# Table one-hots for ten edge columns at once in 16-bit operands, values on the lane side, root product in fp32 beside the sort

## The edit

- The one-hots of the first table are made for ten columns in one instruction, with the column innermost, and all operands in fp16. Before, they were single-column instructions against a scalar per lane.
- The three values now multiply the lane one-hot (128 wide) in place of the tile one-hot (190 wide); three matmuls of 190 columns take the place of one of 380 and one of 190. The matmul operands are read with a step of ten elements (20 bytes).
- The cell one-hots stay one instruction per column, with 20 buffers.
- The root product is one plain fp32 product. W_root stays in its own buffer, and relation 0 is loaded at the start. Six of the ten blocks (before: two) are computed ahead of the columns, beside the scans; the node norms are computed earlier. The other four go in halves between pairs of groups of ten columns.
- The loops over columns are written out in place of hardware loops on blocks.
- The control table is computed during the columns and not behind them. The relation and block one-hots have fp16 operands.
- The second table's one-hots are made for two columns at once.

```diff
-    EARLY = 2
-    COLS = ET // (NB - EARLY)
-    assert COLS * (NB - EARLY) == ET
+    EARLY = 6
+    K = 10
+    GROUPS = ET // K
+    assert GROUPS * K == ET and GROUPS == 4 * (NB - EARLY)
...
+        def root_bank(b):
+            return psT[1] if b < EARLY and b % 2 == 0 else psY[0]
...
+            act.wait_ge(s_iota, 1)
+            nc.scalar.copy(iota_g[:, :, :], iota_i[0:EP, 0:R].unsqueeze(2).broadcast_to((EP, R, ET))
+                           ).then_inc(s_iotas, 1)
...
             def relation_onehot():
-                step(V.tensor_tensor(hot[:, 0:R, :], rel_f[:, :].unsqueeze(1).broadcast_to((EP, R, ET)),
-                                     iota_f[0:EP, 0:R].unsqueeze(2).broadcast_to((EP, R, ET)), ALU.is_equal))
+                dve.wait_ge(s_iotas, 1)
+                step(V.tensor_tensor(hot[:, 0:R, :], rel_h[:, :].unsqueeze(1).broadcast_to((EP, R, ET)),
+                                     iota_g[:, :, :], ALU.is_equal))
...
-            def onehots(c, u):
-                def col(a):
-                    return a[:, bass.ds(c, 1)]
-                V.tensor_scalar(oh_lo1[u][:, :], iota_h[0:EP, 0:P], col(lo_f[:, 0, :]), None, ALU.is_equal)
+            def row_onehots(g):
+                cs, u = slice(g * K, (g + 1) * K), g % 2
+                if g >= 2:
+                    dve.wait_ge(s_tab, (g - 1) * K)
+                if g:
+                    dve.wait_ge(s_rowhot, g)
+                V.tensor_tensor(oh_lo1[:, :, :], iota_k[:, 0:P, :],
+                                lo_f[:, 0, cs].unsqueeze(1).broadcast_to((EP, P, K)),
+                                ALU.is_equal).then_inc(s_lohot, 1)
+                V.tensor_tensor(oh_hi1[u][:, :, :], iota_k[:, :, :],
+                                hi_f[:, 0, cs].unsqueeze(1).broadcast_to((EP, MSG_TILES, K)), ALU.is_equal)
+                dve.wait_ge(s_lohot, g + 1)
                 for n in range(3):
-                    V.tensor_scalar(oh_m1[u][:, n, :], iota_h[0:EP, 0:MSG_TILES], col(hi_f[:, 0, :]),
-                                    col(row_v[:, n, :]), ALU.is_equal, ALU.mult)
-                V.tensor_scalar(oh_c[u][:, :], iota_h[0:EP, :], col(cell_f[:, :]), None,
-                                ALU.is_equal).then_inc(s_hot, 1)
-            AHEAD = 3
-            for c in range(AHEAD):
-                onehots(c, c)
+                    last = V.tensor_tensor(oh_v1[u][:, n, :, :], oh_lo1[:, :, :],
+                                           row_v[:, n, cs].unsqueeze(1).broadcast_to((EP, P, K)), ALU.mult)
+                last.then_inc(s_rowhot, 1)
+                for c in range(g * K, (g + 1) * K):
+                    V.tensor_scalar(oh_c[c % (2 * K)][:, :], iota_h[0:EP, :], cell_f[:, c:c + 1], None,
+                                    ALU.is_equal).then_inc(s_hot, 1)
+            dve.wait_ge(s_iotas, 2)
+            for g in range(2):
+                row_onehots(g)
...
+            def dst_onehots(t, c, u):
+                cs = bass.ds(c, 2)
+                if not (isinstance(t, int) and t == 0):
+                    dve.wait_ge(s_hot2, t)
+                V.tensor_tensor(oh_hi2[:, :, :], iota_2[:, :, :],
+                                hi_f[:, 1, cs].unsqueeze(1).broadcast_to((EP, AGG_TILES, 2)),
+                                ALU.is_equal).then_inc(s_hi2, 1)
+                V.tensor_tensor(oh_lo2[u][:, :, :], iota_2[:, 0:P, :],
+                                lo_f[:, 1, cs].unsqueeze(1).broadcast_to((EP, P, 2)), ALU.is_equal)
+                dve.wait_ge(s_hi2, t + 1)
+                V.tensor_tensor(oh_m2[u][:, :, :, :],
+                                oh_hi2[:, :, :].unsqueeze(1).broadcast_to((EP, 2, AGG_TILES, 2)),
+                                edge_v[:, :, cs].unsqueeze(2).broadcast_to((EP, 2, AGG_TILES, 2)),
+                                ALU.mult).then_inc(s_hot2, 1)
...
+            for g in range(2, GROUPS):
+                row_onehots(g)
+                if g == GROUPS - 3:
+                    control_table()
...
+            def root_transpose(b):
+                pe.wait_ge(s_h, b + 1)
+                if b:
+                    pe.wait_ge(s_dhi, b)
+                transpose_block(rows[0][0:ND, :], 0)
+            def root_half(b, h):
+                if h == 0:
+                    pe.wait_ge(s_dhi, b + 1)
+                    if b >= EARLY:
+                        pe.wait_ge(s_dev, b)
+                    elif b >= 2:
+                        pe.wait_ge(s_dev, b - 1)
+                bank = root_bank(b)
+                for c in range(KC):
+                    last = mm(bank[0:ND, h * BANK:h * BANK + HALF], h_t[b % 2][:, c, 0:ND],
+                              wroot[:, c, h * HALF:(h + 1) * HALF], start=(c == 0), stop=(c == KC - 1))
+                if h == 1:
+                    last.then_inc(s_dprod, 1)
+            def move_group(g):
+                u = g % 2
+                pe.wait_ge(s_rowhot, g + 1)
+                pe.wait_ge(s_hotd, g + 1)
+                for i in range(K):
+                    pe.wait_ge(s_hot, g * K + i + 1)
+                    start = g == 0 and i == 0
+                    for n, at in enumerate((0, MSG_TILES, BANK)):
+                        mm(psT[1][:, at:at + MSG_TILES], oh_v1[u][:, n, :, i], oh_hi1[u][:, :, i], start=start and n != 1,
+                           stop=False, skip_group_check=True)
+                    mm(psY[1][:, 0:NB * R], oh_d[u][:, i, :], oh_c[(g * K + i) % (2 * K)][:, :], start=start,
+                       stop=False, skip_group_check=True).then_inc(s_tab, 1)
+            root_transpose(0)
+            pe.wait_ge(s_rootw, 16)
             for b in range(EARLY):
-                pe.wait_ge(s_h, b + 1)
-                transpose_block(rows[0][0:ND, :], 0)
-                pe.wait_ge(s_dlo, b + 1)
+                if b == EARLY - 1:
+                    tile_owners()
+                root_half(b, 0)
+                root_transpose(b + 1)
+                root_half(b, 1)
                 if b == 0:
-                    pe.wait_ge(s_wlo, 2)
-                else:
-                    pe.wait_ge(s_dev, b)
-                product(b, ND, static_w(0, 0), static_w(0, 1), psT[1]).then_inc(s_dprod, 1)
-            pe.wait_ge(s_sm_in, 3)
-            mm(psY[0][:, 64:64 + TW], masks[:, 0, :], cmpt[:, 0, :], start=True, stop=True).then_inc(s_sm, 1)
-            mm(psY[0][:, BANK:BANK + TW], masks[:, 1, :], cmpt[:, 1, :], start=True, stop=True).then_inc(s_sm, 1)
-            mm(psY[1][:, BANK:BANK + TW], masks[:, 2, :], cmpt[:, 0, :], start=True, stop=True).then_inc(s_sm, 1)
-            mm(psY[1][:, BANK + TW:BANK + TW + 1], masks[:, 1, :], ncol[:, 2:3], start=True,
-               stop=True).then_inc(s_sm, 1)
-            mm(psY[1][0:1, BANK + TW + 1:BANK + TW + 2], mcol[0:G, 5:6], ncol[:, 2:3], start=True,
-               stop=True).then_inc(s_sm, 1)
-            mm(psY[1][0:1, BANK + TW + 2:BANK + TW + 2 + NB], ncol[:, 2:3], upto[:, :], start=True,
-               stop=True).then_inc(s_sm, 1)
-            def move(k, i, start):
-                pe.wait_ge(s_hot, k * COLS + (i + 1))
-                u = i % DEEP
-                if u == 0:
-                    pe.wait_ge(s_hotd, 2 * k + (i // DEEP + 1))
-                mm(psT[1][:, 0:2 * MSG_TILES], oh_lo1[u][:, :],
-                   oh_m1[u][:, 0:2, :].rearrange("p v t -> p (v t)"), start=start, stop=False, skip_group_check=True)
-                mm(psT[1][:, BANK:BANK + MSG_TILES], oh_lo1[u][:, :], oh_m1[u][:, 2, :], start=start, stop=False,
-                   skip_group_check=True)
-                mm(psY[1][:, 0:NB * R], oh_d[:, i // DEEP, u, :], oh_c[u][:, :], start=start,
-                   stop=False, skip_group_check=True).then_inc(s_tab, 1)
-            def root_block(b, peeled):
-                pe.wait_ge(s_h, b + 1)
-                pe.wait_ge(s_dlo, b)
-                transpose_block(rows[0][0:ND, :], 0)
-                for i in range(COLS):
-                    move(b - EARLY, i, peeled and i == 0)
-                    if i == 6:
-                        if peeled:
-                            pe.wait_ge(s_sums, 1)
-                        pe.wait_ge(s_dlo, b + 1)
-                        pe.wait_ge(s_dev, b)
-                        product(0, ND, static_w(0, 0), static_w(0, 1), psY[0], (0,))
-                    if i == 12:
-                        product(0, ND, static_w(0, 0), static_w(0, 1), psY[0], (1,)).then_inc(s_dprod, 1)
+                    group_places()
+            pe.wait_ge(s_sums, 1)
             pe.wait_ge(s_dev, EARLY)
-            root_block(EARLY, True)
-            with pe.Fori(EARLY + 1, NB) as b:
-                root_block(b, False)
-            def dst_move(c, u, start, stop):
-                pe.wait_ge(s_hot2, c + 1)
-                mm(psT[1][:, 0:2 * AGG_TILES], oh_lo2[u][:, :],
-                   oh_m2[u][:, :, :].rearrange("p v t -> p (v t)"), start=start, stop=stop,
-                   skip_group_check=True).then_inc(s_tab2, 1)
```

(121 more changed lines are left out.)

167 lines of the change are left out of this document (78 added, 89 removed).

## What the kernel has to compute

```python
h = jnp.maximum(_layernorm(x, axis=-1), 0.0)
seg = edge_type * n + dst
agg = segment_sum(h[src], seg)                    # per (relation, node)
cnt = segment_sum(ones, seg)
mean = agg / maximum(cnt, 1.0)
h1 = einsum('rni,rio->no', mean, W_rel) + h @ W_root + b_rgcn
xw = h1 @ W_gcn
dinv = rsqrt(segment_sum(ones, dst) + 1.0)
out = segment_sum(xw[src] * (dinv[src] * dinv[dst])[:, None], dst) + xw * (dinv * dinv)[:, None]
return x + out + b_gcn
```

## Baseline

| what | us |
|---|---|
| time before, median of 3 | 1823.05 (1820.82 to 1824.36) |
| the profiled execution, time / its span | 1822.74 / 1820.9 |
| busy in the span: TensorE / VectorE / ScalarE / GpSimd | 1580.6 / 1252.4 / 508.4 / 930.9 |
| scans and small products until the first one-hot | 0 to 103 |
| the 160 columns of the first table, with eight root blocks | 103 to 313 |
| unpacking and start of the tiles | 313 to 340 |
| granted clock, mean of the span | 0.953 |

### Its profile

One profiled execution on the slowest core, in us unless ns is written; L12 is line 12 of the kernel. 1 busy time (PEld: TensorE's weight loads), 2 busy tenths in 40 slices (PEclk: granted clock), 3 DMA queues, 4 the chain that ended last, 5 costly groups with the idle time before them and its releaser, 6 DMA issues.

```text
span 1820.9 us, 35510 instructions
## 1 busy us (share of the span) xinstructions
PE 1580.6 (87%) x8826; PEld 1380.7 (76%) x8827; DVE 1252.4 (69%) x2978; ACT 508.4 (28%) x587; POOL 930.9 (51%) x739
## 2 busy tenths in 40 slices
PE   0277777599999999999999999999999987899998
PEld 0255545599899898988989999989999887855554
DVE  9999999666766766776766655645555541278887
ACT  3034343123223322322322423323323221100000
POOL 2121111466656655665665576656656650077765
PEclk9978887799999999999999999999999997999999
DMA  6210110577787787787688778787787864188997
GB/s 158 89 40 26 34 33 17 172 213 197 189 236 187 188 246 182 183 237 201 183 220 207 195 220 223 197 243 193 214 224 199 232 148 110 60 296 303 310 311 265
DMA packets 99639, 336.10 MB, mean 185 GB/s; under 512 B 16859, under 2 KB 18770, under 8 KB 99608
## 3 DMA queue, kind: packets, MB, share of 16 engines
q0 software_dynamic: 58976, 225.82, 47.5%
q1 hardware_dynamic: 37813, 105.94, 17.6%
q10 hardware_dynamic: 2819, 4.01, 0.7%
HBM read 265.92 MB, written 69.79 MB: 184 GB/s over the span
## 4 chain that ended last, share of the span: by engine, by line
PE 28%; DMA 27%; DVE 19%; issue 14%; POOL 7%; DVEq 2%; ACT 1%; POOLq 0%; SPq 0%; ACTq 0%
DMA node_sums<-y_out,sum_row 13%; DMA h_gathered_too<-h_rows,idx_src 11%; PE psY L1235 6%; PE psY L1090 5%; PE psY L1092 5%; PE psY L1091 5%; POOL node_sums L439 4%; DVE oh_m L857 3%; PE psT L1235 3%; PE psT L1177 3%; POOL h_gathered L426 2%; DMA w_raw<-xw_rows,idx_xw 2%; DVE oh_m L877 2%; DVE oh_c L859 1%; DVE w_ring L706 1%
## 5 line engine op out<-in xcount | busy, mean ns | idle before, releaser
L1090 PE MATMUL psY<-w_ring,a_hi 128*128 (+1 forms) x1848 | 654.8, 354 | 8.9 <-DVE a_lo L732 7.8
L1092 PE MATMUL psY<-w_ring,a_lo 128*128 (+1 forms) x1848 | 628.9, 340 | 0.0
L1091 PE MATMUL psY<-w_ring,a_hi 128*128 (+1 forms) x1848 | 628.8, 340 | 0.0
L439 POOL DMA_INDIRECT node_sums<-y_out,sum_row x136 | 270.6, 1990 | 315.8 <-DMA node_sums<-y_out,sum_row 136.0
L1090 PEld LDWEIGHTS psY<-w_ring,a_hi 128*128 128x128 f32 (+1 forms) x1848 | 356.9, 193 | 12.4 <-DVE a_lo L732 10.8
L1091 PEld LDWEIGHTS psY<-w_ring,a_hi 128*128 128x128 f32 (+1 forms) x1848 | 355.2, 192 | 0.0
L1092 PEld LDWEIGHTS psY<-w_ring,a_lo 128*128 128x128 f32 (+1 forms) x1848 | 353.7, 191 | 0.0
L611 ACT ACTIVATE y_out<-psY,invbuf 128x768 f32<-128x768 f32 x136 | 122.6, 901 | 626.1 <-PE psY L1092 571.7
L979 DVE TENSOR_TENSOR a_lo<-psT,a_hi 128x768 fp32r<-128x768 f32 x137 | 131.0, 956 | 182.2 <-ACT a_hi L595 181.2
L1177 PE MATMUL psT<-same_dst,h_gathered 128*128 128x128 f32 x1644 | 217.5, 284 | 38.0 <-DVE same_dst L955 20.0
L1177 PEld LDWEIGHTS psT<-same_dst,h_gathered 128*128 128x128 f32 x1644 | 204.3, 197 | 52.8 <-issue 33.6
(11 more groups left out here) (216 smaller groups left out, 1500.6 us busy)
## 6 DMA issues: line engine op xcount, KB each, us to landing
w_raw<-in_L_gnn_W_rel_dram SPq DMA_DIRECT2D x34, 2304.0 KB, 14.6
x_nodes<-in_x_dram SPq DMA_DIRECT2D x1, 3360.0 KB
h_rows<-h_gathered ACTq DMA_DIRECT2D x10, 336.0 KB
node_sums<-acc SPq DMA_DIRECT2D x10, 336.0 KB
xw_rows<-acc SPq DMA_DIRECT2D x10, 336.0 KB
out_dram<-acc SPq DMA_DIRECT2D x10, 336.0 KB
acc<-node_sums SPq DMA_DIRECT2D x4, 672.0 KB
w_raw<-xw_rows,idx_xw POOLq DMA_INDIRECT x162, 4.6
```

Source lines behind the costliest of these rows:

```text
L439: nc.gpsimd.indirect_dma_start(sum_dram, bass.IndirectOffsetOnAxis(sum_row[u][:, 0:1], 0), ysb[u][:, :], None, compute_op=ALU.add).then_in ...
L1090: mm(o, hi, w_hi(c, h), start=(c == 0), stop=False)
L1091: mm(o, hi, w_lo(c, h), start=False, stop=False)
L1092: last = mm(o, lo, w_hi(c, h), start=False, stop=(c == KC - 1))
```

## On the chip

New time over old: 1.021, so slower.

The changed kernel takes 1860.7 us (median of 4 runs, 1857.03 to 1864.03), the kernel before 1821.93 us on the same chip (4 runs, 1817.56 to 1824.36). The ratio is 1.021, 95% interval 1.0188 to 1.0232: it became slower, where 1742 us had been forecast. The profiled execution has a span of 1855.2 us, 34.3 us over that of before.

A forecast was written before the change was run, and what follows sets the result against it. The prediction took VectorE to bound the kernel from 103 to 313 us. Columns ending at about 230 us rather than 313, and the 3 us control table off, made 1823 less 80: 1742 us forecast, range 1712 to 1785.

The forecast's parts named there:

- VectorE bounds the columns before, and the batched one-hots free it: First table's columns, 103 to 313 us: VectorE sets the pace; ten columns' one-hots fall from 11 us to 6.3.
- A stepped operand read at half rate, 137 us for eight pairs of groups: TensorE in the columns: 20-byte steps may halve the stepped operand's rate, about 17 us a pair in place of 12.5.
- The low clock: TensorE in the columns: 100 us for eight pairs assumed full clock; a low clock entered only with fourfold stepped reads.
- The adverse case of the forecast: Columns: stepped reads cost TensorE four times, clock low; 27 us a pair, end from 330 us, kernel 1840; slower 0.05.
- The work ahead of the columns: Before the columns: six root blocks, some 8.5 us each, fit the stretch to 103 us but run to 105 to 120.
- The control table off the path, 3 us: At the columns' end: the control table comes off as well, saving 3 us.
- The tiles, within 10 us either way: Tiles behind the columns: bound by TensorE and transfers, so two-column one-hots change little, within 10 us.

## Review

### Why the prediction was wrong

**The main cause.** TensorE's three matmuls per edge column read their moving operand, the tile one-hots, with a step of 20 bytes, at 1.77 ns per element in place of 0.45. A column of the first table costs it 1.17 to 1.29 us and no longer 0.40, so that TensorE and no longer VectorE (1.10 us a column) sets the pace, and the 160 columns end at 363.0 us where they ended at 314.3. With only these one-hots stored contiguously and all else as changed, the columns end at 242.3 us and the kernel takes 1749.06 us, 0.958 of before; as changed it takes 1860.7, 1.021 of before. The layout turns a gain of 4% into a loss of 2%. Without the step the forecast comes out nearly as stated: 242.3 us for the columns where 230 (210 to 260) had been forecast, and 79 us less than before where 81 had been forecast.

**VectorE bounds the columns before, and the batched one-hots free it: right.** It was full for 26.00 of 26.00 us before, and takes 12.53 of 30.00 after. Ten columns of one-hots were forecast at 6.3 us in place of 11. The first two groups of the changed kernel, for which VectorE waits for nobody, took 6.17 us each from start to start (107.78, 113.95, 120.12). With contiguous tile one-hots VectorE bounds the columns again, at 7.17 us a group (171.23 to 178.40), as the instruction of the tile one-hots takes 2.13 us there and not 1.14.

**A stepped operand read at half rate, 137 us for eight pairs of groups: the step that failed.** The forecast took TensorE at 12.5 us for a pair of groups (twenty columns and half a root block). It did name the stepped read, but sized it at twice the time of a contiguous one at most, 17 us a pair, with no row of the old trace to price it, and left the range at columns done by 260 us. The measured factor is 4 (0.337 us against 0.08 to 0.09), and a pair takes 30.7 us (two pairs from 179.94 to 241.29 us, from root half to root half). The adverse case of the forecast had just this, four times the time at a low clock, and gave 27 us a pair, the columns done at 330 us or later and 1840 us; it came out at 363 us and 1861. It was the right mechanism, with a chance of 0.05 for a slower kernel, which was far too small. Its 27 us hold nothing for the clock either, which has some 3 us of the 30.7 (below). The rule that would have warned of it is the one on 16-byte lines in the Trainium skill (SBUF — State Buffer, on cachelines): a step of 20 bytes puts each read on a new line. It speaks of a penalty without a figure; measured was 1.77 ns a read in place of 0.45.

**The low clock: a companion, a small part of the time.** The granted clock fell to a mean of 0.61, most of the time at the lower of its two levels (1.2 and 2.4 GHz), a few columns after the stepped matmuls began, and TensorE's records were full all the while. It does not slow the stepped matmuls (1.01 us for three at the high clock, 1.03 at the low). It adds 0.09 us to the cell matmul and 1 us to a half root block (4.7 to 5.0 us against 3.87), together some 3 us of a pair's 30.7. Read contiguously, the same work had 0.93.

**The stepped load of weights: harmless here.** With the tile one-hots contiguous it takes 138 ns, and 98 with the weights contiguous too, but it overlaps the matmuls, which stay at 245 ns; with the lane one-hots contiguous and the tile one-hots stepped the kernel took 1869.47 us, no better than changed.

**The work ahead of the columns: right in kind, late in time.** Six root blocks in fp32 do run beside the scans, TensorE busy 47.40 of 55 us where it had 20.55 of 58. But the first one-hot came at 107.8 us, against 102.9 before. Five instructions of a sum by halves on VectorE, in the scans, took 11.04 us and not 4.23 while GpSimd added biases beside them. TensorE stood idle for 9.0 us before 107.9 us, waiting for VectorE's comparison of the tile starts, since their small products stand ahead of the last early root block in its order; then the first half of that block took 7.07 us at a granted clock of 0.56, against 3.87 for the second half. The first column's matmul began at 123 us, after the last early root block (105 to 120 had been forecast).

**The control table off the path, 3 us: gained and lost again.** VectorE now copies the table of rows 0.5 us after the last column's cell matmul, where it took 3.5 us. But the last half root block now stands behind the columns, and the first gather waits for its bias addition on GpSimd (369.46 to 371.26 us). It starts 8.5 us after the last column's cell matmul, where it started 5.4 us after it.

**The tiles, within 10 us either way: not quite.** They gained 19.5 us in the profiled pair. The second table's one-hots for two columns at once, put alone into the kernel before, gave 1811.86 us against 1827.86, 16 us less (6 to 20). In the traces the first 80 tiles, which hold that table's columns, took 686.1 us before, 673.4 with this part alone and 672.0 as changed. What the trace books as waits of the second table's matmuls and weight loads for VectorE fell from 67.5 to 57.3 us as changed.

### What to carry to other kernels

A layout has two readers. Putting the batch index innermost gives VectorE its 16-bit rate, but the engine that takes single columns out of it then reads with a step of batch times element size; multiply that out before choosing the batch, since a moving operand of TensorE paid nothing at 4 bytes, 2.4 times at 10 and 4 times at 20. A batch split into short inner groups (pairs of 16-bit values) kept TensorE's read free and gave the fastest kernel here, 1735.48 us in one run, though the tile one-hots then took VectorE 1.94 us a group and not 1.14. When a change frees the engine that bounds, price the operands of the engine that will bound next by their own rows. If no row shows the access pattern, its adverse case deserves a real chance.

### What the runs showed that had not been expected

The price of TensorE's stepped read did not follow its clock: 0.337 us for 190 elements at a step of 20 bytes at the high clock, and 0.343 at the low one. The times at 4, 10 and 20 bytes (0.46, 1.1 and 1.77 ns an element) fit a price for each new 16 bytes, and not one in proportion to the step.

VectorE and GpSimd slow each other. In the changed kernel's timeline a GpSimd addition that takes 1.80 us at its shortest takes 11.02 beside a scan of VectorE, and VectorE's small sums stretch:

```profile
69.31 14.82 DVE L841 TENSOR_TENSOR_SCAN group_scan<-group_scan 125x7040 int16<-125x7040 int16 x1
74.71 11.02 POOL L430 TENSOR_TENSOR acc<-acc,y_out 125x768 f32<-125x768 f32 x1 [5.64 <-ACT acc L575]
...
89.45 11.04 DVE L795 TENSOR_TENSOR group_scan<-group_scan 125x2720 int16<-125x2720 int16 x5
91.04 3.13 POOL L430 TENSOR_TENSOR acc<-acc,y_out 125x768 f32<-125x768 f32 x1
```

Before, the same five sums, with GpSimd idle after 95 us:

```profile
94.37 4.23 DVE L774 TENSOR_TENSOR group_scan<-group_scan 125x2720 int16<-125x2720 int16 x5
```

It looks like waiting, one engine for the other's whole instruction: a VectorE sum of 160 elements took 1.81 us beside a GpSimd addition of 1.80 (from 100.52 and 100.35 us), and 0.33 us when GpSimd was idle (at 105.08). With the root blocks ahead of the columns ten GpSimd additions lie between 65 and 104 us, where there were three, six of them beside these sums, and the sums took 7 us longer. That was read from the traces and not tried by itself.

The 16-bit rate of an element-wise VectorE instruction is lost when one operand is repeated along the innermost index: 1,280 elements took 1482 ns and not 817. The Trainium skill (VectorE: DVE Perf Modes, "Mode 2×_1P — pack two bf16 into one 32-bit read") asks for a step of one element, since two neighbours are read at once; these runs agree, as an operand that is repeated has a step of zero.
